# Windowed cross attention in a decoder layer: three-pass fp32r products for queries and keys, all mask tiles 32x32, the norm applied on the vector engine

### What is the reference?

```python
def xattn(x, cond, Wq, bq, Wk, bk, Wv, bv, Wo, bo):     # x, cond: (32, 64, 512)
    q = einsum('oc,bct->bot', Wq, x) + bq                # W*: (64, 64)
    k = einsum('oc,bct->bot', Wk, cond) + bk
    v = einsum('oc,bct->bot', Wv, cond) + bv
    k, v = pad(k, 8 left, 7 right), pad(v, 8 left, 7 right)
    k_win, v_win = k[:, :, t + w], v[:, :, t + w]        # w = 0..15
    attn = softmax(einsum('bhdt,bhdtw->bhtw', q, k_win) * 8 ** -0.5)
    return einsum('oc,bct->bot', Wo, einsum('bhtw,bhdtw->bhdt', attn, v_win)) + bo

x = x + attention(layernorm(x), ...)
x = x + xattn(layernorm(x), ctx_4096, ...)
x = x + ffn(layernorm(x), ...)                            # relu^2 MLP + routed latent path
```

### Which lines change?

- Queries (from pair 1 on) and keys (from pair 2 on) are made as three fp32r passes in place of one fp32 product. ScalarE makes the high part of rows and context by a copy to fp32r, GpSimd the low part by a subtraction; the weights are split once, ahead of pair 1.
- The layer norm is applied by VectorE (one tensor_scalar with mean and rstd) and no longer by ScalarE; GpSimd's two small operations for the shift are gone.
- The mask of bank 0 is laid on 32x32 tiles as those of the other banks.
- TensorE's waits ahead of the scores stand ahead of the last matmul of the weighted sums before them.
- GpSimd's subtractions for the expert weights are spread over the pairs 3, 4 and the last two, one each, where two stood in pair 3.
- Semaphores for constants are merged into one with a running count.

```diff
--- before.py
+++ after.py
@@ -396,8 +396,6 @@
             o_hi(d, 0)
             if more:
                 q_out(d + 1, 0)
-            else:
-                window.apply_norm(1)
             for r in range(4):
                 exp(d, 1, r)
             if more:
@@ -412,8 +410,9 @@
                 for p in range(2):
                     x_hi(d + 2, p)
             if d == DUOS - 2:
-                window.apply_norm(0)
                 window.scale_biases()
+        window.weights_high()
+        window.rows_high(1)
 
@@ -543,6 +542,8 @@
             else:
                 last_softmax(1, d)
             values_out(d, 1)
+            if d == DUOS - 2:
+                window.apply_norm(0)
             if not more:
                 window.softmax_of(0, 0, slice(0, 2))
             if two:
@@ -553,6 +554,7 @@
             if two:
                 for p in range(2):
                     x_lo(d + 2, p)
+        window.apply_norm(1)
         y_out(DUOS - 1, 1)
 
     def tensor(pe, window):
@@ -793,7 +799,10 @@
             sp.dma_start(xin[:], x_t[m]).then_inc(x_loaded, 16)
 
         def load_key(m):
-            work.wait_full(sp, "K", m - 1)
+            if isinstance(m, int) and m <= 2:
+                work.wait_full(sp, "K", m - 1)
+            else:
+                wait(sp, clo_ready, m - 2)
             sp.dma_start(cin[:], c_t[m]).then_inc(c_loaded, 16)
 
...
         def add_norm(m):
             wait(pool, aggr_done, m + 1)
             pool.tensor_tensor(veps[:], mv[:, 1:2], eps[:], ALU.add).then_inc(veps_done, 1)
             wait(pool, veps_done, m + 1)
             pool.tensor_tensor(rstd[:], veps[:], pow_half[:], ALU.pow).then_inc(rstd_done, 1)
-            wait(pool, rstd_done, 3 * m + 1)
-            pool.tensor_tensor(shift[:], mv[:, 0:1], rstd[:], ALU.mult).then_inc(rstd_done, 1)
-            wait(pool, rstd_done, 3 * m + 2)
-            pool.tensor_tensor(shift[:], shift[:], minus[:], ALU.mult).then_inc(rstd_done, 1)
+
+        def weights_low():
+            pool.wait_ge(biases_ready, 3)
+            pool.tensor_tensor(w_hl[1][:], w_sb[:], w_hl[0][:].bitcast(F32), ALU.subtract).then_inc(w_lo, 1)
+
+        def cond_low(m):
+            wait(pool, chi_ready, m - 1)
+            pool.tensor_tensor(c_hl[1][:], cin[:], c_hl[0][:].bitcast(F32), ALU.subtract).then_inc(clo_ready, 1)
+
+        def rows_low(m):
+            wait(pool, xhi_ready, m)
+            pool.tensor_tensor(x_hl[1][:], xln[:], x_hl[0][:].bitcast(F32), ALU.subtract).then_inc(xlo_ready, 1)
 
         def spread_keys(m):
             wait(pool, work.freed_sem("K"), work.before("K", m) + 1)
@@ -895,16 +909,24 @@
             ins.then_inc(kmask_ready, 1)
 
         def slot(i):
+            if isinstance(i, int) and i == 0:
+                weights_low()
+            elif real(i + 1):
+                cond_low(i + 1)
+            if real(i + 1):
+                rows_low(i + 1)
             if real(i + 2):
                 add_norm(i + 2)
             if real(i + 1):
                 spread_keys(i + 1)
-            if isinstance(i, int) and i in (3, LAST - 1, LAST):
-                for k in {3: (0, 1), LAST - 1: (2,), LAST: (3,)}[i]:
-                    early.up_low(pool, k)
+            if isinstance(i, int) and i in EXPERT_SLOTS:
+                early.up_low(pool, EXPERT_SLOTS.index(i))
+
+
+        EXPERT_SLOTS = (3, 4, LAST - 1, LAST)
 
         def rest():
-            steps(pool, slot, LAST - 2, LAST, first_full=4)
+            steps(pool, slot, LAST - 2, LAST, first_full=5)
             for c in range(KC):
                 early.lat_low(pool, c)
 
...
     def scalar(act):
 
-        def apply_norm(m):
-            wait(act, rstd_done, 3 * m + 3)
-            if not (isinstance(m, int) and m == 0):
-                work.wait_full(act, "Q", m - 1)
-            act.activation(xln[:], xin[:], ACT.Identity, bias=shift[:, 0:1], scale=rstd[:, 0:1])\
-               .then_inc(xln_ready, 1)
+        def rows_high(m):
+            wait(act, xln_ready, m + 1)
+            work.wait_full(act, "Q", m - 1)
+            act.activation(x_hl[0][:], xln[:], ACT.Copy).then_inc(xhi_ready, 1)
+
+        def cond_high(m):
+            wait(act, c_loaded, 16 * m + 16)
+            work.wait_full(act, "K", m - 1)
+            act.activation(c_hl[0][:], cin[:], ACT.Copy).then_inc(chi_ready, 1)
+
+        def weights_high():
+            act.activation(w_hl[0][:], w_sb[:], ACT.Copy).then_inc(biases_ready, 1)
 
@@ -988,7 +1016,8 @@
                 exp(i, 1, r)
             v_out(i, 1)
             if real(i + 2):
-                apply_norm(i + 2)
+                cond_high(i + 2)
+                rows_high(i + 2)
             if isinstance(i, int) and i == 3:
                 early.up_high(act, 1)
 
...
+        def apply_norm(m):
+            wait(dve, rstd_done, m + 1)
+            if isinstance(m, int) and m == 1:
+                work.wait_full(dve, "Q", 0)
+            elif not isinstance(m, int) or m > 1:
+                wait(dve, xlo_ready, m - 1)
+            dve.tensor_scalar(xln[:], xin[:], mv[:, 0:1], rstd[:, 0:1], ALU.subtract, ALU.mult).then_inc(xln_ready, 1)
 
@@ -1072,6 +1109,8 @@
             if real(i - 1):
                 o_out(i - 1, 1)
             softmax_of(i, 1)
+            if real(i + 2):
+                apply_norm(i + 2)
             if real(i - 1):
                 y_out(i - 1)
             o_out(i, 0)
...
     def tensor(pe):
+        def split_weights(i):
+            return lambda a, k: w_hl[a][:, i, :]
+
         def query(m):
-            wait(pe, xln_ready, m + 1)
             work.wait_free(pe, "Q", m)
-            pe.matmul(work.tile("Q")[:], w_two["q"], xln[:], start=True, stop=True).then_inc(work.full_sem("Q"), 1)
+            if isinstance(m, int) and m == 0:
+                pe.wait_ge(xln_ready, 1)
+                ins = pe.matmul(work.tile("Q")[:], w_two["q"], xln[:], start=True, stop=True)
+            else:
+                if isinstance(m, int):
+                    pe.wait_ge(w_lo, 1)
+                wait(pe, xlo_ready, m)
+                ins = split3(pe, work.tile("Q")[:], split_weights(0), lambda b, k: x_hl[b][:], 1)
+            ins.then_inc(work.full_sem("Q"), 1)
 
         def key(m):
-            wait(pe, c_loaded, 16 * m + 16)
             work.wait_free(pe, "K", m)
             if isinstance(m, int) and m == 0:
                 pe.wait_ge(w_loaded, 16)
                 wait_attention(pe, "K")
             if isinstance(m, int) and m == 1:
                 wait_attention(pe, "K1")
-            pe.matmul(work.tile("K")[:], w_two["k"], cin[:], start=True, stop=True)\
-              .then_inc(work.full_sem("K"), 1)
+            if isinstance(m, int) and m < 2:
+                pe.wait_ge(c_loaded, 16 * m + 16)
+                ins = pe.matmul(work.tile("K")[:], w_two["k"], cin[:], start=True, stop=True)
+            else:
+                wait(pe, clo_ready, m - 1)
+                ins = split3(pe, work.tile("K")[:], split_weights(1), lambda b, k: c_hl[b][:], 1)
+            ins.then_inc(work.full_sem("K"), 1)
 
         def values(m, h):
@@ -1122,22 +1175,24 @@
                                     start=False, stop=True)
             ins.then_inc(work.full_sem(u), 1)
 
-        def scores(m, p):
-            n = 2 * m + p
+        def before_scores(m, p):
             if p == 0:
                 work.wait_read(pe, "Q", m)
                 wait(pe, kmask_ready, m + 1)
             for r in range(4):
-                wait(pe, score_freed[r], n)
+                wait(pe, score_freed[r], 2 * m + p)
+
+        def scores(m, p):
+            n = 2 * m + p
+            if isinstance(m, int) and m == 0:
+                before_scores(m, p)
             if isinstance(m, int) and n == 0:
                 for r in range(4):
                     pe.wait_ge(attention.score_freed[r], 2 * DUOS)
-                pe.wait_ge(band_ready, 4)
+                pe.wait_ge(const_step, 17)
                 pe.wait_ge(bias_loaded, 16)
                 pe.matmul(score[0][:, DIM - 1:DIM], w_two["o"], bias["v"], start=True, stop=True)
-            pe.matmul(score[0][:, 0:2 * HQ * KEYS], ident_b[:],
-                      band[:].unsqueeze(1).to_broadcast([P, 2 * HQ, KEYS]), start=True, stop=False)
-            for r in range(1, 4):
+            for r in range(4):
                 rows = slice(r * QB, (r + 1) * QB)
                 for j in range(4):
                     pe.matmul(score[r][j * QB:(j + 1) * QB, 0:2 * HQ * KEYS], ident_b[rows, rows],
@@ -1168,6 +1223,7 @@
                 prob_transposes(m, p, r)
 
         def attend(m, p):
+
             u = f"O{p}"
             work.wait_free(pe, u, m)
             work.wait_read(pe, f"V{p}", m)
@@ -1179,6 +1235,8 @@
                     at = (s * HPR + g) * VC
                     for j in range(4):
                         blk = j // 2 * 8 + (2 * p + s) * 2 + j % 2
+                        if (s, g, j) == (1, HPR - 1, 3) and real(m + 1):
```

(78 more changed lines are left out.)

### What does the profiler show before the change?

The page is one execution under the profiler, slowest core; times in us unless marked ns, Lnnn a source line. Parts: engine busy times, 40 slices in busy tenths (PEclk is TensorE's granted clock), DMA queues, the critical chain, the costliest instruction groups (busy, mean ns, idle before and its releaser), DMA issues. The chain is left out here.

```text
span 821.4 us, 30456 instructions
## 1 busy us (share of the span) xinstructions
PE 772.1 (94%) x12874; PEld 649.5 (79%) x12874; DVE 511.3 (62%) x1088; ACT 435.4 (53%) x905; POOL 317.7 (39%) x393
## 2 busy tenths in 40 slices
PE   5899999999999888999999999986999999999996
PEld 5788888888888666777777777754898898898894
DVE  5768877788876965776776776623554354355342
ACT  5645455554554466898888888853432332332330
POOL 3423334433433542262242242214562462462462
PEclk9999999999999998999999999997999999999999
DMA  7111102023101021342422323204120120120110
GB/s 274 61 38 43 54 26 79 3 78 117 53 28 41 27 81 40 132 162 77 115 64 77 115 64 132 88 28 161 58 78 27 51 77 26 51 77 0 51 52 26
DMA packets 31454, 58.07 MB, mean 71 GB/s; under 512 B 3872, under 2 KB 4128, under 8 KB 31392
## 3 DMA queue, kind: packets, MB, share of 16 engines
q1 hardware_dynamic: 31392, 57.18, 21.4%
HBM read 44.59 MB, written 12.58 MB: 70 GB/s over the span
## 5 line engine op out<-in xcount | busy, mean ns | idle before, releaser
L287 POOL TENSOR_TENSOR a_stage<-a_stage,a_rs 128x512 f32<-128x512 f32 x64 | 65.7, 1045 | 106.4 <-DVE a_rs L468 106.2
L1020 DVE TENSOR_REDUCE b_mx<-bank 128x8 f32<-128x384 f32 x128 | 67.8, 550 | 24.2 <-PE bank L1150 24.2
L1492 ACT ACTIVATE c_relu<-bank 128x256 f32<-128x256 f32 x64 | 24.3, 380 | 100.6 <-PE bank L119 100.6
L954 ACT ACTIVATE b_probT<-bank 128x512 f32<-128x512 f32 x128 | 66.4, 605 | 20.4 <-PE bank L1163 20.2
L119 PE MATMUL bank<-c_xT_hi,e_up_hi 128*128 128x256 f32 x256 | 72.3, 283 | 1.5 <-DVE c_xT_lo L1547 1.5
L119 PE MATMUL bank<-c_xT_lo,e_up_hi 128*128 128x256 f32 x256 | 72.1, 282 | 0.0
L119 PE MATMUL bank<-c_xT_hi,e_up_lo 128*128 128x256 f32 x256 | 72.1, 282 | 0.0
L892 POOL TENSOR_TENSOR b_kmask<-b_k_flat,b_place_of 128x1024 f32<-128x1024 f32 x32 | 60.0, 1895 | 31.0 <-PE bank L1150 31.0
L1024 DVE TENSOR_TENSOR b_prob<-bank,b_mx 128x384 f32<-128x384 f32 x128 | 67.4, 548 | 0.0
L341 ACT ACTIVATE a_stage<-a_stage 128x512 f32<-128x512 f32 x64 | 40.3, 630 | 49.3 <-DVE a_stage L460 48.9
L1163 PE MATMUL bank<-ident,b_prob 128*128 128x128 f32 x512 | 63.7, 278 | 0.1
(11 more groups left out here) (201 smaller groups left out, 2159.8 us busy)
## 6 DMA issues: line engine op xcount, KB each, us to landing
a_xin<-in_x SPq DMA_DIRECT2D x8, 512.0 KB, 4.0
a_xres<-in_x SPq DMA_DIRECT2D x16, 256.0 KB, 3.4
after_attention<-a_yo SPq DMA_DIRECT2D x16, 256.0 KB, 2.0
b_xin<-after_attention SPq DMA_DIRECT2D x16, 256.0 KB, 2.7
b_xres<-after_attention SPq DMA_DIRECT2D x16, 256.0 KB, 3.3
b_cin<-in_ctx SPq DMA_DIRECT2D x16, 256.0 KB, 2.9
b_cin_v<-in_ctx SPq DMA_DIRECT2D x16, 256.0 KB, 2.7
after_window<-b_yo SPq DMA_DIRECT2D x16, 256.0 KB, 2.7
```

The costliest lines, as they stand in the source:

```text
L287: pool.tensor_tensor(prob[:, r], prob[:, r], rs[:, r].unsqueeze(2).to_broadcast([P, GH, SEQ]), ALU.mult).then_inc(prob_ready, 1)
L954: act.activation(probT[:, r], work.tile(u)[:].rearrange("p (g t) -> p g t", t=P), ACT.Copy)\
L1020: dve.tensor_reduce(mx[:, r, :], scores_of(r), AX_X, ALU.max).then_inc(mx_ready, 1)
```

### How long did it take before?

| | before |
|---|---|
| median of 3 runs (lowest, highest) | 824.08 us (822.41, 825.96) |
| the profiled execution: its time, its span | 823.08 us, 821.4 us |
| mean granted TensorE clock | 0.985 |
| busy over the span: PE, DVE, ACT, POOL | 772.1, 511.3, 435.4, 317.7 us |
| busy in one slot of the window phase (420.28 to 435.56 us, 15.28 us): PE, DVE, ACT, POOL | 14.92, 10.74, 12.83, 4.87 us |
| granted clock in that slot | 1.00 |

### What was predicted before the run?

TensorE's instruction stream was taken to bound the windowed cross attention. Savings of 1.04 us a slot over some 15.5 slots make 16 us, less 1 us for late handovers from ACT: 809 us, range 802 to 817.

### Did it help?

Run time went down by 1.1%.

The changed kernel took 815.51 us (median of 4 runs, 813.68 to 817.37) beside 823.47 us before: a ratio of 0.989 (95% interval 0.986 to 0.993), 8.0 us or about 1% faster. The forecast was 809 us with a range of 802 to 817: the direction and the range held, the gain was about half of the 15 us forecast.

What follows compares the result with a forecast made beforehand.

Steps and rivals of the forecast that it cites:

- TensorE's stream bounds the window phase: Windowed cross attention: TensorE's matmuls, busy 14.92 of a 15.28 us slot, set the pace; what leaves the stream leaves the time.
- The products: Two products a slot: three fp32r passes take 0.70 us against 0.86 us for plain fp32, saving 0.32 us a slot.
- The mask of bank 0: Ahead of the scores: sixteen small tiles take about what twelve take, so 0.26 us goes twice a slot, 0.52 us.
- The early waits: Waits one matmul earlier give back a third of 0.26 us idle before the mask, about 0.1 us twice: 0.2 us.
- ScalarE and GpSimd keep up: Per slot: ScalarE gains 0.4 us, to 13.2 us, without new waits; GpSimd has room for two subtractions of about 1 us.
- The other side that was named: Copy, subtraction, product chain late: each slot waits over 1 us for split rows, about 15.6 us, 829 us; slower given 0.04.

### Why was the prediction right in direction and twice too large?

**What the change did.** The changed kernel is 1% faster (815.5 us against 823.5, ratio 0.989 with an interval of 0.986 to 0.993) because a slot of the window phase, in which TensorE's instruction stream sets the pace, went from 15.25 to 14.75 us. Two parts shorten it and one lengthens it. The fp32r products alone brought the slot to 14.91 us (0.33 us less, kernel 817.2 us against 824.3). The small mask tiles are worth 0.45 us: with the full mask put back into the changed kernel the slot was 15.20 us. The early waits cost 0.26 us when put alone into the kernel before (slot 15.50 us) and 0.29 us among the other parts (15.20 us beside 14.91 us). The three steps from 15.25 over 14.91 and 15.20 to 14.75 us add up to the whole by themselves; the check is that the waits cost the same alone. In round numbers, -0.33 - 0.45 + 0.28 = -0.50 us a slot.

**TensorE's stream bounds the window phase: right.** PE was busy 14.38 of 14.75 us after the change and had no wait for another engine in steady slots. With all ten waits of a slot asked ahead of the first weighted sums, the two stretches from first weighted sum to mask lost 0.77 us, 0.08 us came back ahead of one of them, and the slot shrank by the difference, from 14.75 to 14.07 us.

**The products, forecast -0.32 us a slot: right in size, but not all where it was forecast.** The forecast set 0.70 us for three passes against 0.86 us for the plain fp32 product. The three passes held the stream 435.92 - 435.14 = 0.78 us, since the first steps by 0.32 us and only the others by 0.23 us, so the product itself gave 0.08 us. The other 0.08 us came from the transposes ahead of it, which took 1.80 us before and 1.72 us after from their first start to that of the product; why wasn't tested. Together that is the 0.16 us forecast, twice a slot; that the two halves add up to it is luck.

**The mask of bank 0, forecast -0.52 us: nearly right.** The forecast was that the distance of 0.26 us between the full mask matmul and the small tiles goes, twice a slot, and that sixteen small tiles take what twelve take. It brought 0.45 us. The distance did go. Only 0.155 us of it is the matmul itself (measured by issuing it twice); about 0.1 us is the step from a 128x128 matmul to 32x32 tiles, which went with the matmul. What was mis-sized is the four additional small tiles: from the first small tile to the end of the scores it was 435.78 - 434.38 = 1.40 us before and 433.42 - 431.98 = 1.44 us after, 0.04 us more, twice a slot. The weight loads show the step that went. Before, the loader is idle 0.19 us ahead of the small loads:

```profile
434.09 0.10 PEld L1138 LDWEIGHTS bank<-b_band,ident_b 128*128 128x128 bf16 x1 [0.33 <-issue]
434.37 0.12 PEld L1143 LDWEIGHTS bank<-b_band,ident_b 32*32 32x32 bf16 x12 [0.19 <-issue]
```

After, they follow the load of the last weighted sum by 0.03 us:

```profile
431.81 0.14 PEld L1240 LDWEIGHTS bank<-b_vaug,b_probT 128*32 128x32 f32 x2 [0.34 <-issue]
431.98 0.14 PEld L1198 LDWEIGHTS bank<-b_band,ident_b 32*32 32x32 bf16 x16
```

The step from the weighted sums (128x32 tiles) to the mask is not free either: the last weighted sum starts 0.13 to 0.14 us ahead of the mask, be it small tiles or the full matmul (0.14 us with the early waits alone put into the kernel before), where one inside the run takes 0.02 us. The Trainium skill, page "TensorEngine Tiling (Array Packing)", section "Key Properties", says that a change of the tiling mode drains TensorE. The trace agrees in so far as each change of tile size in these stretches costs about 0.1 us: 0.25 us in place of 0.16 from 128x128 to 32x32, and 0.13 in place of 0.02 from 128x32 to 32x32. In the second case the type and the length of the matmuls change as well, and no run separates the two. The change took one of the two steps away; the other stayed.

**The early waits, forecast -0.2 us a slot: wrong, and the step that failed.** The 0.26 us of idle time ahead of the full mask was put down to issue, and a third of it was expected back when the same waits were asked one matmul earlier. They cost 0.28 us more instead. The time between the first weighted sum and the mask grows with the number of semaphores that are asked inside that stretch, although every one had been met: 1.20 us with none, 1.27 with one, 1.46 with three, 1.45 to 1.50 with four, 1.65 to 1.67 with six, 0.06 to 0.09 us for each on average. The kernel before asked the same six and four behind the last weighted sum and needed 1.54 and 1.36 us, 0.12 us less each time. TensorE's rows at the end of the stretch show why. (The x counts are of the records in a narrow window.) Before, with six waits between the last weighted sum and the mask:

```profile
433.67 0.20 PE L1182 MATMUL bank<-b_vaug,b_probT 128*32 128x18 f32 x2
434.12 0.32 PE L1138 MATMUL bank<-b_band,ident_b 128*128 128x384 bf16 x1 [0.26 <-issue]
```

After, with the six waits ahead of the last weighted sum:

```profile
431.37 0.20 PE L1240 MATMUL bank<-b_vaug,b_probT 128*32 128x18 f32 x2
431.84 0.21 PE L1240 MATMUL bank<-b_vaug,b_probT 128*32 128x18 f32 x2 [0.28 <-issue]
431.98 0.34 PE L1198 MATMUL bank<-b_band,ident_b 32*32 32x384 bf16 x2
```

With no wait in the stretch, all of them asked ahead of the first weighted sum:

```profile
414.93 0.20 PE L1240 MATMUL bank<-b_vaug,b_probT 128*32 128x18 f32 x2
415.06 0.38 PE L1198 MATMUL bank<-b_band,ident_b 32*32 32x384 bf16 x16
```

The six waits hold the stream about as long in either place: 434.12 - 433.67 = 0.45 us before, 431.84 - 431.37 = 0.47 us after. The step from the last weighted sum to the mask takes 0.13 us with no wait at all. Before, it ran inside the stop; after, it comes behind it (431.98 - 431.84 = 0.14 us), while the weighted sum that now stands behind the stop took 0.02 us in the run. So this slot became 0.47 + 0.14 - 0.45 - 0.02 = 0.14 us longer here, and 0.15 us from its first weighted sum to its mask (1.52 to 1.67 us). The change did not shorten the stop, and it uncovered a step that the stop had hidden. That the two overlapped before is read from these distances and not from a run of its own.

The Trainium skill, page "Perfetto Trace Analysis", section "Identifying Dependency Chains", says that an instruction that waits on several engines may have separate semaphore instructions put in front of it. The trace has no row for them; it agrees in so far as the stop grows with further waits.

**ScalarE and GpSimd keep up: right.** ScalarE's busy time rose by 0.23 us a slot where 0.4 was forecast (copies of 0.63 and 0.61 us, but overlapping with their neighbours), and it waited 0.9 us for TensorE ahead of the oT copy even so. With the waits ahead of the first weighted sums, at a slot of 14.07 us, it still waited 0.69 us.

**The sum.** Forecast 1.04 us a slot, measured 0.50. The wait term accounts for 0.48 us of the 0.54 missing (forecast -0.20, measured +0.28), the mask term for 0.07. In whole time the kernel gained 8.0 us, which is 16 slots of 0.50 us; that it fits so well is partly chance. Of the 8.3 us by which the window phase shrank in the profiles, the twelve steady slots give 5.9 us. The other 2.4 us lie in its first and last slots, which the forecast had left at nothing, and can't be given to a part of the change: the last two slots took 33.8 us before and 32.9 us after, but 31.4 to 33.8 us over the other profiles, and the granted clock from 310 to 330 us was 0.79 and 0.87 before, 1.00 and 0.83 after.

**The other side that was named**, a chain of copy, subtraction and product that comes late in every slot, did not happen: no steady slot of the changed kernel shows TensorE waiting for a split row.

### What carries over to other kernels?

When an engine is bound by its own instruction stream, count the semaphores that are asked in the middle of a run of short instructions, and where: here ten waits that had been met cost 0.77 us of a 14.75 us slot (1.67 + 1.50 - 2 x 1.20). Ask them ahead of the run, where 0.08 us of that was left, or ask only the last of several that one engine gives in order, which saved 0.45 us a slot for six waits fewer. A stop can also hide a step of the stream: if the waits move ahead of the last instruction of the run, the step to what follows is paid on top. Price an instruction that is to be removed by the distance between starts on both sides of it, and check with a doubled one how much of that distance is its own.

### What did the runs show of the hardware that was not expected?

- A semaphore wait that is already met has a price on TensorE's stream, 0.06 to 0.09 us each on average among 128x18 fp32 matmuls, 128 of which otherwise take 1.20 us. Six such waits behind a 128x512 fp32 projection showed no price, and four behind 128x128 fp32 matmuls 0.08 us together.
- From the last 128x32 weighted sum to the mask the stream takes 0.13 us, against 0.02 us for a weighted sum in the run, and this step is hidden when a stop for waits stands between the two (0.45 us with it before, 0.47 + 0.14 us where the stop stands one weighted sum earlier).
- An additional full 128x128 bf16 matmul of 384 columns holds the stream 0.155 us, yet removing the only one, with four small tiles in its place, gave 0.225 us: with it went a step of about 0.1 us from 128x128 to 32x32 tiles.
- Three fp32r passes of 512 columns held the stream 0.78 us in place of 0.86 us for the plain fp32 product, and the transposes ahead of them became 0.08 us shorter as well.
- GpSimd's subtraction of 128x512 to fp32r took 1.28 us and VectorE's norm 0.65 us; both fitted beside the rest, with GpSimd busy 7.0 us and VectorE 11.3 us of a slot.
